# LayerNorm rows by one VectorE operation, and modulation as a multiply and an add over a whole bank

### What is the reference?

```python
def _ln(x):
    mu = jnp.mean(x, axis=-1, keepdims=True)
    var = jnp.var(x, axis=-1, keepdims=True)
    return (x - mu) * jax.lax.rsqrt(var + EPS)
...
# block 0
xm = _ln(x) * (1.0 + sc_sa) + sh_sa      # adaptive: modulated by the sequence
qkv = xm @ qkv_w + qkv_b
x = x + g_sa * (_attend(q, k, v) @ sa_proj_w + sa_proj_b)
xn = _ln(x)                              # plain
x = x + _attend(q of xn, k, v of context) @ ca_proj_w + ca_proj_b
xm = _ln(x) * (1.0 + sc_ff) + sh_ff      # adaptive
x = x + g_ff * (gelu(xm @ fc1_w + fc1_b) @ fc2_w + fc2_b)
# block 1: cross attention, x and context both adaptive
# block 2: as block 0, with a LayerNorm of the context too
# block 3: LayerNorm with gamma and beta, attention over a bank of 64 prototypes, routed experts, gate
```

### What was edited?

VectorE normalises both halves of the rows, each by one scalar-tensor-tensor (subtract the mean, multiply by the reciprocal deviation, which is broadcast along the row). ScalarE's instruction and GpSimd's instruction for its bias go. Modulation is two instructions over all 256 columns of the bank in place of four over 64: a multiply that writes back into the bank, and an add that moves it to SBUF. The add is a step of its own ("shift", "kvshift") in the order of the streams, so other streams' steps can stand between the two; the bank is held until the add. SEQUENCE is a new string of 4,626 characters in place of 4,434: one more for each of the 192 new steps.

```diff
+    before = [("kvnorm", kv)] + ([("kvshift", kv)] if isinstance(kv[1], tuple) else []) if kv else []
...
 def columns(how):
-    return [("normal", None), ("cols", how)]
+    return [("normal", None), ("cols", how)] + ([("shift", how)] if isinstance(how, tuple) else [])
...
 SEQUENCE = (
-    "f21022200011122220000f0f20023f0101112210f2333014f23114443330000f421002222f0001031f02202222f111102f02"
...
+    "24f13f0522021f1120220110100120f0022001f10021123322003f321002001ff32202020031030f132f3200231032221410"
...
-        if kind == "l3_below":
+        if kind in ("shift", "kvshift", "l3_below"):
             freed[FOR_VECTOR] += 1
             freed_at[FOR_VECTOR, pending.pop(s)] = freed[FOR_VECTOR]
...
-                        count.next(rstd_in[s])
-                        nc.gpsimd.tensor_scalar(minus[s][:, :], moments[s][:, 1, 0:1], -1.0, rstd[s][:, 1:2], ALU.mult, ALU.mult).then_inc(minus_in[s], 1)
...
                     if kind == "cols":
-                        count.next(rows_normed[s], 2)
+                        count.next(rows_normed[s])
...
-                def modulate(dst, src, s, how):
-
-                    for tb in range(GROUP):
-                        m = nc.vector.tensor_scalar(dst[:, tb, :], src[:, tb * SEQ:(tb + 1) * SEQ], mod[s][:, how[0], tb:tb + 1],
-                                                    mod[s][:, how[1], tb:tb + 1], ALU.mult, ALU.add)
-                    return m
...
                     if kind == "normal":
                         count.next(rstd_in[s])
-                        nc.vector.tensor_scalar(n_rows[s][:, 0, :], x_rows[s][:, 0, :], moments[s][:, 0, 0:1], rstd[s][:, 0:1],
-                                                ALU.subtract, ALU.mult).then_inc(rows_normed[s], 1)
+                        for t in range(2):
+                            m = nc.vector.scalar_tensor_tensor(out=n_rows[s][:, t, :], in0=x_rows[s][:, t, :], scalar=moments[s][:, t, 0:1],
+                                                               in1=rstd[s][:, t:t + 1].broadcast_to([D, D]),
+                                                               op0=ALU.subtract, op1=ALU.mult)
+                        m.then_inc(rows_normed[s], 1)
...
-                        modulate(nT[s], banks.take(), s, arg).then_inc(v_emptied, 1)
+                        held[s] = banks.take()
+                        makes("scaled", s, nc.vector.tensor_tensor(bank4(held[s]), bank4(held[s]), over_tokens(mod[s][:, arg[0], :]), ALU.mult))
+
+                    if kind == "shift":
+                        after("scaled", s)
+                        nc.vector.tensor_tensor(nT[s][:, :, :], bank4(held[s]), over_tokens(mod[s][:, arg[1], :]), ALU.add).then_inc(v_emptied, 1)
...
-                        modulate(kvT[s], banks.take(), s, arg[1]).then_inc(v_emptied, 1)
+                        held[s] = banks.take()
+                        makes("scaled", s, nc.vector.tensor_tensor(bank4(held[s]), bank4(held[s]), over_tokens(mod[s][:, arg[1][0], :]), ALU.mult))
+
+                    if kind == "kvshift":
+                        after("scaled", s)
+                        nc.vector.tensor_tensor(kvT[s][:, :, :], bank4(held[s]), over_tokens(mod[s][:, arg[1][1], :]), ALU.add).then_inc(v_emptied, 1)
...
-                    if kind == "normal":
-                        count.next(minus_in[s])
-                        nc.scalar.activation(n_rows[s][:, 1, :], x_rows[s][:, 1, :], ACT.Identity, scale=rstd[s][:, 1:2],
-                                             bias=minus[s][:, :]).then_inc(rows_normed[s], 1)
```

More of the change, by code:

```diff
@@ L153, in cross @@
     query, keys, values, *rest = attention(a)
-    before = [("kvnorm", kv)] if kv else []
+    before = [("kvnorm", kv)] + ([("kvshift", kv)] if isinstance(kv[1], tuple) else []) if kv else []
     return moments(eps) + before + [keys, values] + columns(how) + [query] + rest
@@ new lines @@
+    "54f1225024f1231314040231f10014f1043014400001ff2032001f0304033f10403040302100123322400112011342301112"
+    "4130321023110111253021110511321210310101010312000104001040402102124233013112310322331002140001232100"
+    "0000010202110201411014500342441403201032400000113031002022012111122120210001430112013021302351002000"
+    "1320204331350123030000014201303453112501411115322121225531214422242324354222441241145333154123403135"
+    "3321035541402315113255035310013524531555402140435420244314522141442002533023113130110051442052043020"
@@ new lines @@
+    "3333345520045333122032254202355552412545544354541242402020245355055234401440050001554425200131145325"
+    "1022245332215012510112250231113430145443243245433141410055054051343505045531034503135352053554010131"
+    "5014230415313151303231421030121035524551250330431253035523032315020053322241540410424042455452401434"
+    "1120534145111105144200420114543034100010012352023032141002142120424211224142404231452014503445523435"
+    "1535544434453424131330205500143001053030222310050042055302322125552540252333042525351031555123235342"
@@ new lines @@
+    "3312350311251512525255413540345120413024210115541343444401000520231002343400321511442313103543100310"
+    "1102431531520234204412354220420201410245334120244013442014320243331030050555012330035142110150545131"
+    "3112141315522125232551434232242541223523424335421143210340312414352104545310235300200115533510151532"
+    "4315554202142354444403152120224441513103312013150104405032213400330323453525043335223054555022523525"
+    "1440004354215044424130242032540224520505045541515442021025343315025415111025212223501211250233143414"
@@ new lines @@
+    "0542343245114330053540104554143454555005103540353031235355100131512043041533511313134110102231254035"
+    "5055004303301322255333255320502153320414400241204542425454053442111210445311011541200424140140533010"
+    "1003330224503031221410102214024242353242211414032341412054344054452441453454245531350100255003415003"
+    "0120002253310020554350252522352104245233302253441521053341355135042523432132305431155225123550055511"
+    "2014342114450424113003205210543310023435032111304413210504130214310031301522201524432142341521424342"
@@ new lines @@
+    "4031202010404340214032020353331400001052304535151314205550133114211154305522211225553211434222424235"
+    "4222412441514335314213401335355210345314205315123551103051305055334214344210405302124041415110112245"
+    "3332203344151020040354322004320433253550433352035450552522231424551442305444405231052402340224205052"
+    "4045005515544205012231430255142322135501221151011212502131144343051344232533444141000554051343504405"
+    "5504533053113535243550135100115001411213052203305033134131150035041503253543212025335302314455244523"
@@ new lines @@
+    "0512342040213402425554101441332120534511101531240200103531404000443431130425320203241102142102042145"
+    "2451241245210424144152045533434302444025415004450433112055031033222100005502310055430525252253210425"
+    "2433340225312505301331545513432514531233555120152402504155322451130511342120521433044120400532331004"
+    "4205231110442011305413023310101143052321235204342241425311424424043351202010434002104233302301304050"
+    "1505250304331114205501435531112411305521221252553121434222422435242244141112543335423401313533243154"
@@ new lines @@
+    "4010235151311215305055105300323155520442234450104341415211121453403234152010034045032403122030345353"
+    "3225033345230255554025352521444345155202004404543255040532424102000454210542504121051253124523203242"
+    "1512213255011221502131303144521434324503021300554531324542454455251045043100513503555430301311504130"
+    "4311533115331341003121240551053052054233035013533325001233055002344145224210445442512411250544315201"
+    "1144311054200442154010330340300431301225203130211400321241204242112421424042145440513523443540325455"
@@ new lines @@
+    "4145244312153053005140341200503220300210540005530523552225124052233430253255141215505323123235432235"
+    "0221351431215035555044154035121314101532143451200025004433142354443002110104231501343120310104310153"
+    "3215202532441423254212104543243412420314224333343221430240505050245053024522551522430550523030021020"
+    "3052414144212003522014124114510410420103551305524415530350503352050143553130210431501120030541430135"
+    "1043301105514141420432423144551452051442511543001310021410215011045001511020011515024320231131115530"
@@ new lines @@
+    "1541412435101450153541145344523514105550214034052135044050301143101513110110125221153410012055515234"
+    "0031510555035212312535110515151120041300010313511022144403411452411121144544011542513555041413515435"
+    "5355015452250402230152104323100001103431540101121102115440043515014125102525154404414354450440503503"
+    "0510150530041004415534004011415355452513043532351411430514353451154550415345344504345135350455133335"
+    "4150014401211405113111410040010144010150011151131000013100531101151501451001110130101513031012101000"
@@ L257 @@
+    "10040103420001150134000010"
 )
@@ L337, in frees @@
                 fills[side] += 1
```

(4 more changed lines are left out.)

### What did one profiled run look like?

One profiled execution on the slowest core, in us unless ns is written; L12 is line 12 of the kernel. 1 busy time (PEld: TensorE's weight loads), 2 busy tenths in 40 slices (PEclk: granted clock), 3 DMA queues, 4 the chain that ended last, 5 costly groups with the idle time before them and its releaser, 6 DMA issues. The chain is left out here.

```text
span 1735.5 us, 75191 instructions
## 1 busy us (share of the span) xinstructions
PE 1629.4 (94%) x31141; PEld 1392.2 (80%) x31141; DVE 1477.8 (85%) x4368; ACT 1500.9 (86%) x3896; POOL 834.0 (48%) x1591
## 2 busy tenths in 40 slices
PE   5988999999999999999999999999999999999998
PEld 4767788878888888878888888888888877877887
DVE  6888888988988888888888889888899898899865
ACT  3777898989998999999898988899898988888996
POOL 4434444544545454554454545444555454545441
PEclk9999999999999999999999999999999999999999
DMA  7000000000000000000000000000000000000000
GB/s 235 3 21 3 18 24 24 18 21 12 24 24 24 24 9 18 24 24 24 19 9 24 24 24 24 24 3 24 24 24 24 24 15 18 18 15 15 3 6 16
DMA packets 57792, 41.27 MB, mean 24 GB/s; under 512 B 13552, under 2 KB 56176, under 8 KB 57328
## 3 DMA queue, kind: packets, MB, share of 16 engines
q1 hardware_dynamic: 57456, 36.46, 7.4%
HBM read 31.99 MB, written 4.46 MB: 21 GB/s over the span
## 5 line engine op out<-in xcount | busy, mean ns | idle before, releaser
L1263 DVE TENSOR_REDUCE top<-half 128x32 f32<-128x2048 f32 x160 | 364.9, 2281 | 33.6 <-PE half L969 31.9
L1457 ACT ACTIVATE pT<-half 128x512 f32<-128x512 f32 x640 | 329.4, 605 | 40.6 <-PE half L997 38.7
L786 POOL TENSOR_TENSOR rstd<-shifted,minus_halves 128x2 f32<-128x2 f32 x256 | 183.1, 715 | 291.6 <-DVE shifted L1235 288.9
L1492 ACT ACTIVATE pT<-half,mod 128x64 f32<-128x64 f32 x896 | 195.2, 350 | 11.3 <-PE half L1093 9.8
L969 PE MATMUL half<-k_heads,q_heads 32*128 32x128 f32 x5120 | 186.9, 282 | 8.8 <-DVE kvT L1133 3.4
L814 POOL TENSOR_TENSOR top<-top 128x32 f32<-128x32 f32 x160 | 39.2, 245 | 311.9 <-DVE top L1263 311.5
L1441 ACT ACTIVATE v_cols<-half 64x128 f32<-64x128 f32 x640 | 175.2, 274 | 14.7 <-PE half L956 8.1
L1133 DVE TENSOR_SCALAR nT<-half,mod 128x64 f32<-128x64 f32 x640 | 172.2, 332 | 18.1 <-PE half L846 17.5
L1430 ACT ACTIVATE k_heads<-half,key_bias,own_head_sb 128x256 f32<-128x256 f32 x320 | 163.7, 572 | 25.4 <-PE half L949 23.9
L969 PEld LDWEIGHTS half<-k_heads,q_heads 32*128 32x128 f32 x5120 | 159.8, 188 | 32.3 <-issue 21.8
L1012 PE MATMUL half<-pT,v_cols 128*32 128x64 f32 x10240 | 176.0, 220 | 7.8 <-ACT pT L1457 3.6
(11 more groups left out here) (150 smaller groups left out, 3850.4 us busy)
## 6 DMA issues: line engine op xcount, KB each, us to landing
gates<-gate_store SPq DMA_DIRECT2D x128, 128.0 KB, 3.1
x_rows<-x SPq DMA_DIRECT2D x32, 128.0 KB, 2.8
c_rows<-context SPq DMA_DIRECT2D x32, 128.0 KB, 2.1
out<-n_rows SPq DMA_DIRECT2D x32, 128.0 KB, 1.9
w_sb<-weights SPq DMA_DIRECT2D x1, 1856.0 KB, 7.8
w_sb<-weights SPq DMA_DIRECT2D x2, 512.0 KB, 6.4
logit_bias<-logit_store SPq DMA_DIRECT2D x64, 1.5 KB, 3.5
row_sb<-rows SPq DMA_DIRECT2D x1, 769.5 KB, 8.2
```

The source lines that it names most:

```text
L786: nc.gpsimd.tensor_tensor(rstd[s][:, :], shifted[s][:, :], minus_halves[:, 0, :], ALU.pow).then_inc(rstd_in[s], 1)
L1263: nc.vector.tensor_reduce(term[s][0], halves[HALF_OF[n]][:, :, :].rearrange("p g (c k) -> p g c k", k=SEQ), AX.X, ALU.max).then_inc(tops_r ...
L1457: nc.scalar.activation(turn_cols[s][:, g, :], halves[HALF_OF[n]][:, g, :], ACT.Exp, scale=ATT_SCALE).then_inc(scores_read, 1)
L1492: m = nc.scalar.activation(dst, src[:, at], ACT.Silu, bias=mod[s][:, k, tb:tb + 1])
```

### How fast was the old version?

| | |
|---|---|
| median of three executions | 1740.38 us (1738.21 to 1746.38) |
| the profiled execution's own time | 1737.27 us |
| its span in the trace | 1735.5 us |
| TensorE (PE) matmul busy | 1629.4 us, 94% |
| VectorE (DVE) busy | 1477.8 us, 85% |
| ScalarE (ACT) busy | 1500.9 us, 86% |
| GpSimd (POOL) busy | 834.0 us, 48% |
| granted TensorE clock, mean | 0.997 of full speed |

### What was predicted before the run?

The prediction took TensorE to set the pace, with nothing the change touches bounding the kernel alone. Shorter ScalarE queues and rows ready together were to win 12 of TensorE's 74 us of idle time, giving 1728 us, range 1698 to 1755.

### Faster or slower?

The kernel now needs 1.5% less time.

| | before | after |
|---|---|---|
| median | 1741.24 us | 1714.27 us |
| span in the trace | 1735.5 us | 1714.1 us |
| TensorE busy, and its idle time in the span | 1629.4, 106.1 us | 1620.7, 93.4 us |
| VectorE busy | 1477.8 us | 1516.9 us |
| ScalarE busy | 1500.9 us | 1413.6 us |

The ratio of after to before is 0.9845, with a 95% interval of 0.9823 to 0.9866: faster by 1.55%, or 27 us. The median of before is of four executions, the three of the table ahead of the diff among them.

The account below looks back on a forecast made before the run.

Parts of the forecast that it names:

- TensorE sets the pace: Between 87 and 1600 us TensorE is busy for 1439 of 1513 us; only its 74 us of idle time can be won.
- the gain of 12 us: Part of TensorE's 74 us of idle time between 87 and 1600 us that the change was to win.
- shorter ScalarE queues: ScalarE loses 256 instructions, 126.1 us, so less stands ahead of exponentials and head moves; no separate share of the 12 us.
- both halves of the rows being ready together: Normalised rows that TensorE waits for: both halves ready at once, a source of the 12 us without its own share.
- ScalarE's lost work: Normalising on ScalarE: 256 instructions go, 126.1 us, about a twelfth of its work.
- VectorE was to end within about 10 us of its old load: VectorE's whole load: normalising adds 54 us and modulation takes off 48 us.
- Modulation went as priced: Modulation on VectorE: 384 instructions over 256 columns at 0.414 us, about 159 us against about 207, 48 less.
- Normalising was priced at 154 us: Normalising on VectorE: 512 scalar-tensor-tensor instructions at 0.30 us, about 154 us against 99.9, 54 more.
- The forecast's strongest case for slower: Modulation: 192 delays of about 0.41 us between multiply and add, a quarter exposed, cost 20 us; about 1760 us; slower 0.21.

### Why the prediction had the direction and not the size

The kernel became faster by 27 us (1741.24 to 1714.27 us), where 12 us were forecast, and the time lies inside the range given. The main cause of the outcome is the new stream order together with the new operations: with the order of before the new operations made the kernel slower, 1770.92 us, and in the new order the old operations made it much slower, 1870.61 us. Only both together are faster, and both operations are needed: in the new order, ScalarE's half of the rows put back alone gave 1864.7 us, and the old modulation put back alone 1747.48 us.

| | order of before | new order |
|---|---|---|
| operations of before | 1741.24 | 1870.61 |
| new operations | 1770.92 | 1714.27 |

- That TensorE sets the pace, and that the gain can only come out of its idle time, held for the larger part. Over the two profiled spans its idle time fell by 12.7 us and its busy time by 8.7 us, of 21.4 us; what shortened its busy time was not shown.
- The step that failed is the gain of 12 us, laid to shorter ScalarE queues and to both halves of the rows being ready together. The new order had no term in the sum. By the runs, the operations alone cost 30 us in the order of before, and the order then gives back 57 us. So the direction was in part luck: the reasons given for it did not make the kernel faster by themselves. Rows that are ready together could also win next to nothing, as TensorE's matmuls had waited only 1.8 us for normalised rows before; after, they wait 22.6 us.
- ScalarE's lost work is worth something in the new order; in the order of before it was not tried by itself. With the new order and 256 spare activations of the same size on ScalarE, which nothing waits for, the kernel took 1749.49 us, 35 us more. With the wait for GpSimd's result put ahead of each of them it took 1771.16 us. With ScalarE really writing half of the rows it took 1864.7 us, although VectorE then had less to do: the transposes waited 92.8 us for ScalarE in 82 waits, where in the changed kernel they wait 22.6 us for VectorE. What the change removes from the chain is thus above all a second engine, whose queue holds other streams' work too, between the statistics and the transposes. In that last run GpSimd's bias instruction was back as well, so the cost of the chain through ScalarE includes the wait for it. About 43 of the 150 us by which it was slower are longer busy time of TensorE, at a mean granted clock of 0.975 against 0.996.
- The order of before suited the old operations. With them in the new order, the transposes waited 89.7 us for ScalarE's half of the rows, which ended later than VectorE's in 203 of 256 cases (in the kernel before, in 151). A part of this may be distance: 61 of 224 transposes have at most three steps of other streams between them and their normal step in the new order, where 19 had in the old one, and 54 of the 101 us in which TensorE stood idle ahead of transposes of rows lie ahead of those 61. But ahead of the 19 near ones of the kernel before TensorE stood idle for only 0.7 us in all, so distance is not the whole of it; what else in the order does it stays open.
- VectorE was to end within about 10 us of its old load. It has 39 us more. Modulation went as priced: 159 us, 48 us less. Normalising was priced at 154 us from a scalar-tensor-tensor that reads one operand from PSUM, and took 205.9 us, as the section on the hardware explains. A nearer price stood in the trace of before: the old normalising group read x_rows from SBUF and was busy for 99.9 us in 256, which makes 200 us for 512.
- The forecast's strongest case for slower was that other work slips between multiply and add while the bank stays held, to 1760 us, a time above its own range. It did not come: with the shifts put right behind their multiplies the kernel took 1727.9 us, 14 us more than with steps between them. Where the kernel was slower with the new operations, in the old order, no step stood between multiply and add.

### What carries over to other kernels?

Where all engines run in one given order of interleaved steps, the operations and the order are one change: price neither alone, and compare all four combinations before laying a gain to either. A dependent step shared by two engines finishes with the later of two queues, here mostly ScalarE's; moving it all to one engine can pay even if that engine then has more to do than the one relieved, but here only with the new order. Price a new instruction by a group with the same operand memories, and look at its largest duration as well as its mean.

### What did the runs show of the hardware?

In the changed kernel the scalar-tensor-tensor that reads x_rows and the reciprocal deviation from SBUF took 243 ns at the least, 345 in the median and 1137 at most; the one that reads a PSUM operand never took over 352 ns. Both from the trace of the changed kernel, with minimum, median and maximum in ns:

```profile
L1231 DVE SCALAR_TENSOR_TENSOR n_rows<-x_rows,moments,rstd x512: 243/345/1137, 16.3 to 1680.3; 128x128 f32<-128x128 f32 x171
```

```profile
L1359 DVE SCALAR_TENSOR_TENSOR n_rows<-half,probs,n_rows x128: 306/341/352, 220.5 to 1709.3; 128x128 f32<-128x128 f32 x128
```

What stands beside the slow ones can be counted in the trace. Of the 512, 153 overlapped a GpSimd operation over 256 or 512 columns. They took 682 ns in the mean, and 118 of them over 400 ns. The other 359, with no GpSimd operation or a narrow one beside them, took 342 ns in the mean and never over 379. The excess of the 153 is 52 us in all, as much as the 205.9 us lie above the 154 us of the forecast. Of the 128 with a PSUM operand 34 overlapped such a wide operation too, and took at most 351 ns.

A stretch of the timeline of the changed kernel shows one slow pair, VectorE and GpSimd alone: start, length, engine, line.

```profile
842.12 0.74 POOL L796 TENSOR_TENSOR lifted<-gates,row_sb 128x256 f32<-128x256 f32 x1
842.18 1.62 DVE L1231 SCALAR_TENSOR_TENSOR n_rows<-x_rows,moments,rstd 128x128 f32<-128x128 f32 x2 [0.47 <-POOL rstd L786]
842.93 0.72 POOL L799 TENSOR_TENSOR lifted<-x_rows,lifted 128x256 f32<-128x256 f32 x1
843.61 0.78 POOL L796 TENSOR_TENSOR lifted<-gates,row_sb 128x256 f32<-128x256 f32 x1
843.73 0.59 DVE L1359 SCALAR_TENSOR_TENSOR n_rows<-half,probs,n_rows 128x128 f32<-128x128 f32 x2
```

The pair takes 1.62 us beside two GpSimd operations of 0.74 and 0.72 us, where the six pairs before it took 0.51 to 0.62 us; the pair with a PSUM operand runs beside a third GpSimd operation in 0.59 us. The Trainium skill, in "SBUF — State Buffer", section "Who interferes with whom", says that a VectorE instruction with two SBUF inputs contends with a GpSimd instruction that reads SBUF, and one with at most one SBUF input outside the two-port modes does not. This stretch agrees with both halves of the rule: 1.62 us for the first kind and 0.59 us for the second. Two such operands are not the only slow case: the tensor-scalar of the kernel before, which reads x_rows alone from SBUF as a tensor, took up to 1189 ns, and all 45 of its 256 instructions over 400 ns overlapped such a wide GpSimd operation; whether it ran in a two-port mode no run shows. No run here took GpSimd's operations away, so the overlap is shown, and that it is the cause is read from it.
